# Two attention layers on eight cores: the values products of the second layer are issued in pairs

### What is the reference?

```python
# second layer; B, C, H, W = 2, 128, 56, 56; 8 heads of 16; n = H * W = 3136
xn = (x - mean) / jnp.sqrt(var + EPS) * gamma
xf = xn.reshape(B, C, n)
qkv = jnp.einsum('oc,bcn->bon', w_qkv, xf)
q, k, v = jnp.split(qkv, 3, axis=1)              # each to (B, 8, 16, n)
sim = jnp.einsum('bhdi,bhdj->bhij', q, k) * scale
bias = _cpb_bias(H, cpb_w0, cpb_b0, cpb_w1, cpb_b1, cpb_w2, cpb_b2)
sim = sim + bias[None]
attn = _stable_softmax(sim)
out = jnp.einsum('bhij,bhdj->bhdi', attn, v)     # the values products
out = out.reshape(B, HEADS * DIM_HEAD, n)
out = jnp.einsum('oc,bcn->bon', w_out, out).reshape(B, C, H, W)
return out + residual
```

### What does the change do?

In the second layer the kernel before issues, at the end of each step, the values products of the step before it (in LIFTED those of two steps before). Afterwards a step of odd number issues none, and a step of even number issues those of both steps before it, one after the other. The products, their number, their shapes and the buffers are the same. After the last step both versions issue those that are left.

```diff
@@ -1232,10 +1232,9 @@
                         for pair in PLAN.pairs[s, "b"]:
                             first_pass1(*pair)
                     beside(s, "b")
-                    if STEPS[s - 1] and STEPS[s - 1][0] is not LIFTED and s > BASE[FIRST1]:
+                    if STEPS[s][1] % 2 == 0 and s > BASE[FIRST1]:
+                        values(s - 2)
                         values(s - 1)
-                    elif STEPS[s - 1] and STEPS[s - 2][0] is LIFTED:
-                        values(s - 2)
                 else:
```

### Where does the old version spend its time?

The page is one execution under the profiler, slowest core; times in us unless marked ns, Lnnn a source line. Parts: engine busy times, 40 slices in busy tenths (PEclk is TensorE's granted clock), DMA queues, the critical chain, the costliest instruction groups (busy, mean ns, idle before and its releaser), DMA issues.

```text
span 1030.1 us, 18745 instructions; the slowest of 8 cores (1016.2 to 1030.1 us)
## 1 busy us (share of the span) xinstructions
PE 950.1 (92%) x7175; PEld 319.3 (31%) x7175; DVE 741.7 (72%) x1930; ACT 621.6 (60%) x823; POOL 294.9 (29%) x329
## 2 busy tenths in 40 slices
PE   1899999999999999999998899999999999999997
PEld 0232223232232323332333334433343333333322
DVE  3876888688877888788876667766686766556453
ACT  1165777587776888678766763135544555455675
POOL 4101116355353464546412111235420001011100
PEclk9577989698897999899999989999999999999998
DMA  4000027010000100011004022304444444452560
GB/s 139 0 1 1 2 45 172 14 33 14 18 11 11 36 21 11 13 30 36 20 13 152 1 60 67 85 26 110 111 111 111 110 111 110 110 119 63 116 153 7
DMA packets 24480, 61.08 MB, mean 59 GB/s; under 512 B 7720, under 2 KB 8064, under 8 KB 24232
## 3 DMA queue, kind: packets, MB, share of 16 engines
q1 hardware_dynamic: 17064, 51.95, 21.0%
q0 software_dynamic: 7328, 7.94, 3.3%
HBM read 58.12 MB, written 1.72 MB: 58 GB/s over the span
## 4 chain that ended last, share of the span: by engine, by line
PE 79%; DVE 13%; ACT 3%; issue 3%; DMA 1%; POOL 0%; SPq 0%; DVEq 0%; ACTq 0%; POOLq 0%
PE P L1033 22%; PE P L942 12%; PE P L1010 10%; DVE maxes L1453 7%; PE P L954 6%; PE P L1057 6%; PE P L990 4%; PE P L1117 3%; PE P L1026 2%; PE P L961 2%; PE P L995 2%; DVE junk L1476 1%; PE P L1094 1%; PE P L1137 1%; ACT probs L1289 1%
## 5 line engine op out<-in xcount | busy, mean ns | idle before, releaser
L1289 ACT ACTIVATE probs<-P 128x896 f32<-128x896 f32 (+1 forms) x560 | 476.6, 878 | 229.1 <-PE P L1010 139.5
L1453 DVE TENSOR_REDUCE maxes<-P 128x1 f32<-128x392 f32 (+1 forms) x800 | 402.9, 557 | 88.0 <-PE P L942 86.6
L1476 DVE CUSTOM_DVE_ANT_1 junk<-P,mstage 112x392 bf16<-112x392 f32 x448 | 232.4, 563 | 112.8 <-PE P L954 108.6
L1033 PE MATMUL P<-probs,vals 128*17 128x224 f32 (+2 forms) x2912 | 289.5, 472 | 0.2 <-ACT probs L1289 0.2
L942 PE MATMUL P<-keys,q_stack 24*128 24x392 f16 (+1 forms) x800 | 193.7, 364 | 21.3 <-DVE maxes L1453 11.9
L942 PEld LDWEIGHTS P<-keys,q_stack 24*128 24x128 f16 (+1 forms) x800 | 55.9, 93 | 258.8 <-DVE maxes L1453 139.4
L995 PE MATMUL P<-q_two,keys 25*128 25x448 f16 x672 | 131.1, 381 | 0.0
L791 POOL TENSOR_SCALAR high<-projected,marks 128x448 f16<-128x448 f32 (+1 forms) x33 | 45.5, 1380 | 243.4 <-ACT projected L1298 242.9
L1010 PE MATMUL P<-bstage,flip 112*56 112x448 f16 (+1 forms) x784 | 115.1, 389 | 0.0
L954 PE MATMUL P<-keys,q_stack 48*112 48x392 f16 x448 | 93.3, 371 | 12.1 <-DVE maxes L1476 8.6
L1033 PEld LDWEIGHTS P<-probs,vals 128*17 128x17 f32 x2912 | 49.2, 97 | 92.7 <-issue 70.7
(11 more groups left out here) (153 smaller groups left out, 793.6 us busy)
## 6 DMA issues: line engine op xcount, KB each, us to landing
mstage<-t_bf SPq DMA_DIRECT2D x64, 343.0 KB
bstage<-t_hi SPq DMA_DIRECT2D x12, 686.0 KB
bstage<-t_lo SPq DMA_DIRECT2D x12, 686.0 KB
mstage<-t_back SPq DMA_DIRECT2D x8, 686.0 KB
rwide<-d_rden POOLq DMA_DIRECT2D x11, 224.0 KB, 5.0
sums<-d_rden POOLq DMA_DIRECT2D x11, 224.0 KB, 5.1
wg<-in_wg POOLq DMA_DIRECT2D x6, 386.0 KB, 4.7
src<-in_x SPq DMA_DIRECT2D x1, 1568.0 KB, 10.7
```

Of the source, the lines that this page charges most:

```text
L1033: last = mm(P[32 * h:32 * h + HD + 1, PV, own], table[:, kt, h, :], probs[:, REAL[s] % 3, h, own], start=kt == 0 and part == 0, stop=kt == ...
L1289: A(probs[:, n % 3, 2 * p:2 * p + 2, 0:w], P[:, bank:bank + 2, 0:w], ACT.Exp).then_inc(exp_done, 1)
L1453: V.tensor_reduce(out=maxes0[0:size, unit.i % 2, t, HALVES[r], c:c + 1], in_=P[0:size, bank_of(job), 0:HALF], op=ALU.max, axis=AX.X).then_ ...
L1476: V.tensor_tensor_reduce(out=junk[:, PLAN.nth[job] % 3, 0:KC].rearrange("q (n a) -> q n a", n=W), in0=P[0:QT, bank_of(job), 0:KC].rearrang ...
```

### How long did it take before?

| what | value |
|---|---|
| time, median of three runs | 1025.61 us |
| profiled execution: time / span of its slowest core | 1031.91 us / 1030.1 us |
| TensorE busy | 950.1 us (92%) |
| VectorE busy | 741.7 us (72%) |
| ScalarE busy | 621.6 us (60%) |
| chain that ended last | TensorE 79%, VectorE 13%, ScalarE 3% |
| of that chain, values products (line 1033) | 22% of the span |
| TensorE busy from 900 to 960 us | 20.00 of each 20 us |

### What happened to the run time?

Slower: a run takes 2.9% more time than it did.

The kernel with paired values products takes 1061.05 us (median of four runs, 1054.56 to 1069.34) against 1029.8 us for the kernel before measured beside it: ratio 1.0289, 95% interval 1.024 to 1.0338. It is slower by 2.9%; the prediction was 1041 us. The profiled execution took 1064.81 us, its slowest core 1063.0 us.

A forecast was written before the change was run, and what follows sets the result against it. The prediction took TensorE to bound the second layer. Losses of 14.5 us in light odd steps and 7 us in LIFTED, less 5.6 us saved, summed to 16 us, so 1041 us, range 1030 to 1053.

The forecast's parts named there:

- TensorE bounds the second layer before the change: Second layer: a light step of the wide units is TensorE's 3.05 us, with a second loop of 2.91 us close below.
- An odd light step still takes 2.9 us: Wide units: 2.17 us of TensorE work left, still about 2.9 us; even step grows 0.88 us; 0.7 us lost per pair.
- In the last unit a pair of steps takes 3.8 us for 3.3: LIFTED: TensorE stands still for an exponential with no values products before it; 14 x 0.5 = 7 us lost.
- Only light odd steps lose: First three units: about 11, 7 and 3 such steps in third, second and first; 21 x 0.7 = 14 to 15 us lost.
- the sum: Second layer: 14.5 us for light odd steps plus 7 us for LIFTED less 5.6 us saved, 16 us slower.
- The granted clock could fall: TensorE's new idle time could lower its clock, a way to more than 2%; slower by over 2% given 0.30.
- Two sets in a row save 0.1 us: Paired values products save one change of operation, estimated 0.1 us per pair, 5.6 us over 56 pairs.

### Why was the prediction wrong?

The main cause: in the kernel before, each step's values products filled time in which TensorE would otherwise wait for the two engines, VectorE and ScalarE, that empty the PSUM banks it writes into. Paired, they make every even step about 0.75 us longer in the two wide units (0.57 and 0.50 us in the two narrow ones, first and last), and the odd steps, which have lost 0.88 us of work (0.69 us in the narrow units), give only part of it back. A light odd step gives back 0.14 us with two first-pass pairs, nothing with one pair or in the last unit. (A first-pass pair is two products of the next unit's scores, of which VectorE takes the maxima; a step is light with at most two such pairs and no projection beside its own products.) With VectorE's first pass and ScalarE's exponentials both cut to an eighth of their columns, the paired kernel stood 6.8 us above the unpaired one with the same cuts, over the second layer's steps; uncut, it stood 32.2 us above. Of these 32.2 us, 7.4 us go with a lower clock of TensorE in five steps.

Point by point:

- *TensorE bounds the second layer before the change.* Right for the light steps. With both other engines' work halved, the unpaired kernel kept its light steps of 3.05 us. Heavy steps of the kernel before, with three first-pass pairs, were in part held by VectorE already: TensorE waited 0.43 us for it in one, and with both other engines' work at an eighth they fell from 4.19 to 3.83 us.
- *An odd light step still takes 2.9 us, for ScalarE's exponentials, and the pair loses about 0.6 us net.* The size was right: the odd step took 2.91 us and the even one 3.80, 6.71 us for 6.10. The reason was half of it. With ScalarE's exponentials halved the odd steps stayed at 2.91 us, since TensorE's fourth first-pass product waits 0.50 us for VectorE to read one of the ring's three banks; with VectorE's work halved instead they took 2.84 us, for ScalarE. With both halved they fell to 2.70 us.
- *In the last unit a pair of steps takes 3.8 us for 3.3.* Right: 3.85 us, with TensorE empty for 0.58 us until an exponential was done. There is no first pass there, and halving the exponentials alone took the pair to 3.57 us.
- *Only light odd steps lose: 11 in the third unit, 7 in the second, 3 in the first, as the others have enough work of TensorE.* This is the step that failed. The work was counted for TensorE alone. Heavy odd steps of the second unit had 4.19 us and were counted as giving back all of their 0.88 us; they gave back 0.2 to 0.3 us, because VectorE lets those products out one at a time. Odd steps of the first unit with a projection gave back 0.42 us of 0.69, others there between nothing (2.57 us before and after) and all of it (4.61 to 3.92 us). With VectorE's first pass alone halved, the heavy ones fell from 3.88 to 3.27 us and those with a projection from 3.06 to 2.79 us, and the whole kernel from 1061.05 to 1037.04 us (one run). Unit by unit, with the clock's share taken off, the steps became 4.0, 7.4, 7.8 and 5.5 us longer, where the sum, less 0.1 us for each of a unit's 14 pairs, had 0.7, 3.5, 6.3 and 5.6 us: the light steps of the last unit were sized right, and most of what was missed lies in the first two units, where most of the steps counted as free are.
- *The granted clock could fall: named as a risk, no term of the sum.* This was missed too. It fell in five places of the second layer on most cores, and the steps there grew by 7.4 us more than others of their kind. The rows below show one. With VectorE's work halved the falls in the first three units were gone on seven of eight cores, and with ScalarE's work halved the one at the start of the last unit was (4.03 us to 2.61 us): in those runs they went with the waits. The fall in the third step of the third unit is not so plain. With both engines' work halved it was there on seven cores, and on six cores of the unpaired kernel with the same cuts. It comes behind a wait of 1.50 us for a chain of denominators, which the kernel before has as well, without a fall. What decides there stays open.
- *Two sets in a row save 0.1 us.* An estimate, for which no row was given; they saved 0.13 us, 1.63 us for 2 x 0.88.

The sum was 16 us; the second layer's steps became 32.2 us longer, of which 7.4 us go with the lower clock and 24.8 us with the waits. The prediction had the mechanism, but for one of the two engines, for too few steps, and without the clock.

What stays open: the 6.8 us that are left with both engines' work at an eighth. Light odd steps with two first-pass pairs (2.55 us) still wait 0.25 us for VectorE there. 2.3 us are the third step of the third unit, 8.75 us paired and 6.48 us unpaired; the clock fell in it on all eight cores of the paired kernel and on four of the unpaired one. 2.1 us lie in the last unit and 2.4 us in the rest. These shares were not separated further.

### What carries over to other kernels?

Work that TensorE did here, in the order of its program, between two hand-overs hid the answer of the engine on the other side. Before such work is moved or batched, ask of every product around it which buffer it waits for and how long that buffer's reader takes, also where the step looks heavy: a step that was long in TensorE's work was still held by a ring of three banks. What batching saved here is 0.13 us per pair of steps; what it can lose is the whole of the work that was hiding something (0.75 us in a wide step that gave nothing back), so batch only work that hides nothing.

### What did the hardware show beyond that?

TensorE's clock fell from 2.4 to 1.2 GHz behind short waits. On core 5 three of the five falls came behind waits of at most 0.80 us each; the one at the head of the third unit came behind 1.50 us, and the one at the start of the last unit behind 1.10 us. TensorE's timeline on core 5 in the first unit, after the change:

```profile
673.44 0.37 PE L954 MATMUL P<-keys,q_stack 48*112 48x392 f16 x1 [0.50 <-DVE maxes L1475]
...
676.14 0.37 PE L954 MATMUL P<-keys,q_stack 48*112 48x392 f16 x1 [0.50 <-DVE maxes L1475]
...
678.70 0.37 PE L954 MATMUL P<-keys,q_stack 48*112 48x392 f16 x1 [0.60 <-DVE maxes L1475]
679.27 1.83 PE L1057 MATMUL P<-src,wg 128*128 128x448 f32 x2 [0.21 <-DVE maxes L1475]
```

and the same place before the change:

```profile
673.23 0.37 PE L954 MATMUL P<-keys,q_stack 48*112 48x392 f16 x1 [0.50 <-DVE maxes L1476]
...
678.48 0.37 PE L954 MATMUL P<-keys,q_stack 48*112 48x392 f16 x1 [0.60 <-DVE maxes L1476]
679.06 0.99 PE L1057 MATMUL P<-src,wg 128*128 128x448 f32 x2 [0.21 <-DVE maxes L1476]
```

Before, TensorE waited 0.50 and 0.60 us here, 5.25 us apart, with a step's values products between; after, a further wait of 0.50 us stands between them, 2.6 us ahead of the last, and the same projection takes 1.83 us instead of 0.99 us. The Trainium skill, "TensorE: Matmul & The Clock Gate", section "A second HAM failure mode: psum-queue depth-cycling", tells of a kernel whose cycling through PSUM banks left TensorE idle for moments between groups of products, often enough for the clock to swing between its two levels. This trace agrees in the place shown: the fall (0.65 granted in the 4 us from 678 us) comes where products wait for a ring of PSUM banks. The fall at the head of the third unit does not fit it: there TensorE waited for ScalarE's part in the denominators.
